# Token innermost in the one-hot rows, factors and scaled rows of an expert layer, and another order of units

## What was changed

Four tiles change their layout, so that the token stands innermost, and two constants are repeated to match: RUN = 8 tokens form a run. A call of onehot has now two instructions of 1024 elements in place of sixteen of 128, with two tensor operands in place of one tensor and one scalar for a partition. turnedh becomes bf16. scale and low_one_hot keep their instruction count and their number of elements. split_factors writes each part as a contiguous row. The reads follow: pick reads low_hot with a step of 128 elements, and spread reads its weights with a step of 8 elements and its moving columns with one of 16.

```diff
-        turnedh = sb("turnedh", [P, P])
+        turnedh = sb("turnedh", [P, P], BF16)
-        iotah = sb("iotah", [P, HI], BF16)
-        iotal = sb("iotal", [P, SPAN], BF16)
+        iotah = sb("iotah", [P, HI, RUN], BF16)
+        iotal = sb("iotal", [P, SPAN, RUN], BF16)
-        low_hot = sb("low_hot", [P, P, SPAN], BF16)
-        high_hot = sb("high_hot", [P, ONE_HOTS, CHUNK, HI], BF16)
-        scaled = sb("scaled", [P, SCALED, CHUNK, PARTS, SPAN], BF16)
+        low_hot = sb("low_hot", [P, SPAN, P], BF16)
+        high_hot = sb("high_hot", [P, ONE_HOTS, RUNS, HI, RUN], BF16)
+        scaled = sb("scaled", [P, SCALED, PARTS, SPAN, CHUNK], BF16)
-        factors = sb("factors", [P, P, PARTS], BF16)
+        factors = sb("factors", [P, PARTS, P], BF16)
...
-                        ins = mm(ps[:, k * SPAN:(k + 1) * SPAN], high_hot[:, use % ONE_HOTS, k, :], scaled[:, use % SCALED, k, a, :],
+                        ins = mm(ps[:, k * SPAN:(k + 1) * SPAN], high_hot[:, use % ONE_HOTS, k // RUN, :, k % RUN], scaled[:, use % SCALED, a, :, k],
...
-                shape = [P, P, SPAN]
-                v.tensor_tensor(full(low_hot), turnedl[:, :].unsqueeze(2).broadcast_to(shape),
-                                iotal[:, :].unsqueeze(1).broadcast_to(shape), ALU.is_equal).then_inc(low_ready, 1)
+                shape = [P, SPAN, P // RUN, RUN]
+                v.tensor_tensor(low_hot[:, :, :].rearrange("p l (n r) -> p l n r", r=RUN),
+                                turnedl[:, :].rearrange("p (n r) -> p n r", r=RUN).unsqueeze(1).broadcast_to(shape),
+                                iotal[:, :, :].unsqueeze(2).broadcast_to(shape), ALU.is_equal).then_inc(low_ready, 1)
...
-                v.tensor_tensor(full(picks), ps[:, :].rearrange("p (t l) -> p t l", l=SPAN), low_hot[:, at, :], ALU.mult).then_inc(drained["pick"], 1)
+                v.tensor_tensor(full(picks), ps[:, :].rearrange("p (t l) -> p t l", l=SPAN), low_hot[:, :, at].rearrange("p l t -> p t l"), ALU.mult).then_inc(drained["pick"], 1)
...
-                for k in range(CHUNK):
-                    t = CHUNK * n + k
-                    ins = v.tensor_scalar(high_hot[:, use % ONE_HOTS, k, :], iotah[:, :], turnedh[:, t:t + 1], None, ALU.is_equal)
+                for k in range(RUNS):
+                    at = slice(CHUNK * n + RUN * k, CHUNK * n + RUN * (k + 1))
+                    ins = v.tensor_tensor(high_hot[:, use % ONE_HOTS, k, :, :], turnedh[:, at].unsqueeze(1).broadcast_to([P, HI, RUN]),
+                                          full(iotah), ALU.is_equal)
...
-                shape = [P, CHUNK, PARTS, SPAN]
-                v.tensor_tensor(scaled[:, use % SCALED, :, :, :], low_hot[:, at, :].unsqueeze(2).broadcast_to(shape),
-                                factors[:, at, :].unsqueeze(3).broadcast_to(shape), ALU.mult).then_inc(scaled_ready, 1)
+                shape = [P, PARTS, SPAN, CHUNK]
+                v.tensor_tensor(scaled[:, use % SCALED, :, :, :], low_hot[:, :, at].unsqueeze(1).broadcast_to(shape),
+                                factors[:, :, at].unsqueeze(2).broadcast_to(shape), ALU.mult).then_inc(scaled_ready, 1)
```

Three small tiles are laid onto others (bestij and halvesi onto the tile hot, zrest onto zt), and split_places takes part in the bookkeeping of hot's readers for that. The units of layer 0 are numbered anew:

```diff
 def pair_of(n):
 
-    return n // 4, n % 4 // 2, n % 2
+    return 2 * (n // 8) + n % 4 // 2, n % 8 // 4, n % 2
```

All five plans are written anew. Two lines of SP's show the manner:

```diff
-    high:3.0 same:3.0 same:3.1 store0:3.0 stack0:3.0 res:3.0 same:3.2 same:3.3 table:3.0 out:1.0 out:2.0 out:3.0 out:3.1
+    store0:3.0 high:3.0 stack0:3.0 same:3.0 res:3.0 same:3.1 out:1.0 same:3.2 same:3.3 table:3.0 out:2.0 out:3.0 out:3.1
```

More of the change, by code:

```diff
@@ L83 @@
[L83 to L86, removed]
@@ L91 @@
[L91 to L95, removed]
@@ L96 @@
[L96 to L99, removed]
@@ L109 @@
[L109 to L112, removed]
@@ L113 @@
[L113 to L117, removed]
@@ new lines @@
+    max0:0.29/4 max0:0.30/2 max0:0.31/1 spread:0.3/5 spread:0.4/3 down:1.0/0 sim:1.0/42 nm0:0.0/5 sim:1.1/13 spread:0.5/0
+    sc0:0.0/2 sc0:0.1/4 spread:0.6/5 sc0:0.2/1 pv0:0.0 sc0:0.3/3 spread:0.7/0 sc0:0.4/2 pv0:0.1 mix:0.0 sc0:0.5/4 mix:0.1
+    sc0:0.6/5 pv0:0.2 sc0:0.7/1 table:1.0/3 sc0:0.8/0 pv0:0.3 sc0:0.9/2 table:1.1/4 sc0:0.10/5 pv0:0.4 sc0:0.11/1 sc0:0.12/0
+    sc0:0.13/2 pv0:0.5 sc0:0.14/3 table:1.2/5 sc0:0.15/4 pv0:0.6 sc0:0.16/1 pv0:0.7 sc0:0.17/0 table:1.3/2 sc0:0.18/3 pv0:0.8
+    sc0:0.19/4 table:1.4/5 sc0:0.20/1 pv0:0.9 sc0:0.21/0 table:1.5/3 sc0:0.22/2 pv0:0.10 sc0:0.23/4 table:1.6/1 sc0:0.24/5
@@ new lines @@
+    pv0:0.11 sc0:0.25/0 table:1.7/2 sc0:0.26/3 pv0:0.12 sc0:0.27/4 turnw:1.0/5 sc0:0.28/1 sc0:0.29/0 pv0:0.13 sc0:0.30/3
+    sc0:0.31/2 pv0:0.14 pv0:0.15 qkv0:1.0/45 ctx0:0.0/10 norm0:2.0/3 flip0:0.0/2 up:2.0/1 proj0:0.0/0 up:2.1/4 up:2.2/5 up:2.3/3
+    pick:1.0/2 pick:1.1/1 norm1:0.0/0 pick:1.2/4 max0:1.0/5 pick:1.3/3 max0:1.1/2 down:2.0/0 max0:1.2/1 qkv1:0.0/5 max0:1.3/4
+    pick:1.4/2 max0:1.4/3 pick:1.5/0 max0:1.5/1 sim:2.0/54 max0:1.6/2 qkv1:0.1/3 max0:1.7/0 qkv1:0.2/4 max0:1.8/5 sim:2.1/13
@@ new lines @@
+    max1:0.5/31 spread:1.7/2 nm0:1.0/0 mix:1.0 sc0:1.0/4 mix:1.1 sc0:1.1/3 nm1:0.1/2 sc0:1.2/0 table:2.0/1 sc0:1.3/5 table:2.1/4
+    sc0:1.4/3 pv0:1.0 sc0:1.5/0 pv0:1.1 sc0:1.6/5 pv0:1.2 sc0:1.7/1 table:2.2/3 sc0:1.8/4 table:2.3/0 sc0:1.9/2 pv0:1.3
+    sc0:1.10/5 pv0:1.4 sc0:1.11/1 turnw:2.0/4 sc0:1.12/3 table:2.4/2 sc0:1.13/0 table:2.5/5 sc0:1.14/1 pv0:1.5 sc0:1.15/4
+    pv0:1.6 sc0:1.16/3 sc0:1.17/0 pv0:1.7 sc0:1.18/2 table:2.6/1 sc0:1.19/4 table:2.7/5 sc0:1.20/3 pv0:1.8 sc0:1.21/0 pv0:1.9
@@ new lines @@
+    max0:2.11/1 down:3.0/2 max0:2.12/5 spread:2.0/0 max0:2.13/4 spread:2.1/3 max0:2.14/1 spread:2.2/2 max0:2.15/5 spread:2.3/0
+    max0:2.16/4 spread:2.4/3 max0:2.17/1 spread:2.5/2 max0:2.18/5 spread:2.6/0 max0:2.19/4 spread:2.7/3 max0:2.20/1 pv1:0.4
+    max0:2.21/2 mix:2.0 max0:2.22/5 mix:2.1 max0:2.23/0 table:3.0/4 max0:2.24/3 table:3.1/1 max0:2.25/2 pv1:0.5 max0:2.26/5
+    qkv1:1.0/0 max0:2.27/3 qkv1:1.1/4 max0:2.28/2 qkv1:1.2/1 max0:2.29/5 ctx1:0.1/0 max0:2.30/3 table:3.2/4 max0:2.31/2
+    table:3.3/1 max1:1.0/50 nm0:2.0/3 max1:1.1/24 table:3.4/1 sc0:2.0/5 table:3.5/3 nm1:1.0/0 sc0:2.1/2 max1:1.2/45 sc0:2.2/1
@@ new lines @@
+    spread:3.7/4 max0:3.30/1 max1:2.4/02 max0:3.31/5 mix:3.0 nm0:3.0/3 mix:3.1 sc0:3.0/4 max1:2.5/10 sc0:3.1/5 nm1:2.0/2
+    sc0:3.2/3 pv0:3.0 sc0:3.3/4 nm1:2.1/1 sc0:3.4/5 pv0:3.1 sc0:3.5/0 sc0:3.6/3 sc0:3.7/2 pv0:3.2 sc0:3.8/4 pv0:3.3 sc0:3.9/1
+    sc0:3.10/5 sc0:3.11/0 pv0:3.4 sc0:3.12/3 pv0:3.5 sc0:3.13/2 sc0:3.14/4 sc0:3.15/1 pv0:3.6 sc0:3.16/5 pv0:3.7 sc0:3.17/0
+    sc0:3.18/3 sc0:3.19/2 pv0:3.8 sc0:3.20/4 pv0:3.9 sc0:3.21/1 sc0:3.22/5 sc0:3.23/0 pv0:3.10 sc0:3.24/3 pv0:3.11 sc0:3.25/2
@@ L172 @@
+    left:0.2 topv:0.1 left:0.3 topi:0.1 left:0.4 topp:0.1 left:0.5 topw:0.1 left:0.6 max0:0.0 topl:0.1 max0:0.1 places:0.0
     max0:0.2 hs:1.0 left:0.7 max0:0.3 onehot:0.0 max0:0.4 onehot:0.1 max0:0.5 lowhot:0.0 match:0.0 max0:0.6 hs:1.1 max0:0.7
[L173 to L174 removed]
```

225 lines of the change are left out of this document (114 added, 111 removed).

## The computation

```python
x = L0_attn_x                                  # (4, 256, 256)
xn = _layernorm(x)
s = _L0_attn_ref(xn, ...)                      # 32 heads of 8, 8 key/value groups
g = _silu(_L0_ffn_ref(xn, ...))
x = x + s * g
xn = _layernorm(x)
s = _L1_attn_ref(xn, ...)                      # 16 heads of 16, causal, ALiBi slopes
g = _silu(_L1_ffn_ref(xn, ...))                # int8 product with a scale per token
x = x + s * g
```

```python
h = act(jnp.einsum('btd,cd->btc', hidden_states, W_up) + b_up)
h = jnp.einsum('btc,pc->btp', h, W_down) + b_down          # 128 channels
q = jnp.einsum('btp,rp->btr', h, W_q)                      # 8 heads, two halves
sim = jnp.einsum('pbthn,hkpn->pbthk', q, keys)
scores, idx = lax.top_k(sim, K_PER_HEAD)                   # 8 of 45 in each half
...                                                        # sums of pairs, 8 of 64
z = jnp.einsum('btd,bthkd->bthk', h, down_embed[indices])
z = act(z * jax.nn.softmax(sc, axis=-1))
out = jnp.einsum('bthk,bthkd->btd', z, up_embed[indices])  # 2048 experts
```

## Baseline

| | us |
|---|---|
| median of 3 runs | 780.41 |
| lowest and highest | 780.2, 782.55 |
| profiled execution | 779.2 |
| its span, from the first to the last instruction | 777.4 |
| granted TensorE clock, mean | 0.84 |

### Its profile

How to read it: one execution, slowest core, us unless ns; L and a number is a source line. 1 busy time by engine, 2 the same in 40 slices (tenths; PEclk the granted TensorE clock), 3 DMA queues, 4 the chain that set the end, 5 groups by cost and what they waited for, 6 DMA issues and landing times.

```text
span 777.4 us, 14444 instructions
## 1 busy us (share of the span) xinstructions
PE 592.7 (76%) x5498; PEld 368.0 (47%) x5511; DVE 583.1 (75%) x1917; ACT 248.1 (32%) x518; POOL 53.8 (7%) x43
## 2 busy tenths in 40 slices
PE   5924583498788656886968689888967677998997
PEld 4712462373376534642445468532545545513642
DVE  2899999998469999986258999997479995005332
ACT  3541010136552000065621321474411111364213
POOL 5031000003200000012100000212000000000000
PEclk9975695599999755798988899998979777999859
DMA  7332221002043200020062200030152000000000
GB/s 243 118 102 110 110 82 43 2 4 110 1 116 110 109 2 1 3 97 16 0 155 96 86 1 2 3 124 2 50 174 111 1 16 3 0 1 0 15 0 15
DMA packets 15159, 43.39 MB, mean 56 GB/s; under 512 B 3631, under 2 KB 10927, under 8 KB 11986
## 3 DMA queue, kind: packets, MB, share of 16 engines
q1 hardware_dynamic: 14694, 42.26, 16.4%
q10 hardware_dynamic: 396, 0.20, 0.1%
HBM read 39.11 MB, written 3.15 MB: 54 GB/s over the span
## 4 chain that ended last, share of the span: by engine, by line
DVE 57%; PE 27%; issue 8%; DMA 4%; ACT 3%; SPq 1%; ACTq 0%; DVEq 0%
DVE high_hot L1351 10%; DVE nmax L1381 7%; DVE scaled L1359 6%; PE outs L893 5%; PE experts L729 4%; PE turn L874 2%; DVE z L1330 2%; DVE picks L1328 2%; DVE topi L1244 2%; DVE left L1303 2%; PE turn L858 2%; DVE nwide L1390 2%; DVE shared L1312 2%; PE turn L649 2%; DMA shared<-scratchh 2%
## 5 line engine op out<-in xcount | busy, mean ns | idle before, releaser
L1151 ACT ACTIVATE probs<-turn 128x512 f32<-128x512 f32 x176 | 99.0, 597 | 84.4 <-PE turn L858 31.6
L807 PE MATMUL turn<-stackk,stackq 125*128 125x256 bf16 x256 | 59.8, 333 | 43.5 <-DVE nmax L1381 20.6
L1381 DVE TENSOR_REDUCE nmax<-turn 128x2 f32<-128x512 f32 x128 | 87.6, 689 | 6.9 <-PE turn L807 5.7
L1351 DVE TENSOR_SCALAR high_hot<-iotah,turnedh 128x128 bf16<-128x128 bf16 x512 | 91.6, 262 | 0.0
L893 PE MATMUL outs<-probs,v 128*32 128x512 f32 x256 | 70.4, 629 | 15.9 <-ACT probs L1151 10.4
L611 POOL TENSOR_TENSOR dots<-left,dots 128x512 bf16<-128x512 f32 x32 | 43.0, 1349 | 480.1 <-ACT dots L1039 480.1
L719 PE MATMUL turn<-scaled,high_hot 128*128 128x32 bf16 x1536 | 45.3, 183 | 40.2 <-DVE high_hot L1351 15.5
L719 PEld LDWEIGHTS turn<-scaled,high_hot 128*128 128x128 bf16 x1536 | 43.4, 101 | 49.2 <-issue 30.0
L729 PE MATMUL experts<-shared,dots 128*128 128x256 f32 x256 | 59.6, 393 | 4.0 <-DMA stackq<-nmaxT 2.6
L708 PE MATMUL turn<-dots,shared 128*128 128x32 bf16 x1536 | 44.7, 181 | 17.6 <-DVE nmax L1381 11.6
L1425 DVE RECIPROCAL rinv<-turn 128x32 f32<-128x32 f32 (+1 forms) x16 | 4.9, 304 | 68.7 <-PE turn L913 63.8
(11 more groups left out here) (179 smaller groups left out, 950.9 us busy)
## 6 DMA issues: line engine op xcount, KB each, us to landing
shared<-scratchh SPq DMA_DIRECT2D x16, 1024.0 KB, 4.9
shared<-w_up_table SPq DMA_DIRECT2D x4, 2048.0 KB, 8.8
stackq<-scratchq SPq DMA_DIRECT2D x12, 384.0 KB
scratchq<-parts SPq DMA_DIRECT2D x4, 384.0 KB, 2.6
stackk<-scratchk SPq DMA_DIRECT2D x12, 96.0 KB
xnext<-x SPq DMA_DIRECT2D x4, 256.0 KB, 2.9
wup<-w_wup SPq DMA_DIRECT2D x1, 1024.0 KB, 5.4
xres<-x SPq DMA_DIRECT2D x4, 256.0 KB, 10.4
```

Of the source, the lines that this page charges most:

```text
L807: ins = mm(ps[:, t * S:(t + 1) * S], stackq[r, m, t * P:(t + 1) * P], stackk[r, m // QUAD, :], start=True, stop=True)
L1151: fn(probs[:, at % PROBS, :], ps[:, :], ACT.Exp).then_inc(exp_done[layer], 1)
L1351: ins = v.tensor_scalar(high_hot[:, use % ONE_HOTS, k, :], iotah[:, :], turnedh[:, t:t + 1], None, ALU.is_equal)
L1381: v.tensor_reduce(nmax[:, :, m], ps[:, :].rearrange("p (t k) -> p t k", k=S), AX.X, ALU.max, negate=True)\
```

## Expected

DVE was taken to bound the four spread stretches until PE is longer; gains of 16, 12, 3 and 10 us there and 4 outside made 45 us, so 735 us. Its own range was 715 to 760, stated with rivals as 704 to 770.

## Timing with the edit

The edit saved 4.5% of the run time.

The changed kernel takes 746.16 us (743.43 to 748.88, 4 runs) where the kernel before takes 781.06 beside it: a ratio of 0.9551 [0.9508, 0.9594], 35 us less. 735 was forecast, so the direction and most of the size came, and a quarter of the gain did not.

A forecast was written before the change was run, and what follows sets the result against it.

The forecast's parts named there:

- The bound: In the four spread stretches DVE is busy nearly throughout; time taken from it is gained until PE is longer.
- the spread stretches: Four stretches, one per batch, 298 of 777 us, where the rewritten lines stand; to shorten by 16, 12, 3 and 10 us.
- The signs: What the profile after should show: the operations' forecast times, shorter stretches, DVE's share of the chain down, PE's up.
- DVE's prices: Rewritten DVE operations: one-hot instruction about 0.68 us, scaled 0.95, low_hot 2.31; gains 1.41, 0.80 and 2.2 us a call.
- The value between the bounds: Running cost of the three rewritten DVE operations: 0.53 ns an element, between 0.28 and 1.06.
- no change: Rival: rewritten DVE operations stay at 1.06 ns an element; one-hot gains 11 us, picks lose 14; about 781 us, chance 0.10.
- Picks: The product L1328 reads low_hot by single elements 256 bytes apart: +0.45 us for each of 32, from +0 to +0.45.
- Spread calls: PE's strided weights and moving columns: 48 loads of 1.35 us taken as doubled, +1.3 us a call, between 0 and +4.2.
- 4 outside: Outside the stretches, one-hot and low_hot gains less picks net 11 us; 4 counted, as DVE is not always the bound there.
- The moves: Spreads, mix and stores change places in the order of work; gains and waits taken to cancel, 0 with ±8 us.
- The slower one: Rival: strided weight loads cost 115 ns a pair, +4.2 us a call, PE bounds all stretches; 806 us, chance 0.13.
- The faster rival: Strided reads cost PE and DVE nothing, so DVE's savings count in full, 67 us; 713 us, chance 0.22.

The follow-up runs named there:

- both2c: The changed kernel with runs of two tokens instead of 8 or 16 in all four tiles, same instruction counts and order: 704.17 us, ratio 0.9031 to the kernel before.
- both4c: The changed kernel with runs of four tokens, so steps of 8 bytes for weights, columns and picks: 707.57 us, ratio 0.906 to the kernel before.
- both2_oldplans: Runs of two tokens in all four tiles, under the five plans and order of units of the kernel before: ratio 0.9016 to the kernel before.
- all_packed: The changed kernel with spread's weights and moving columns and the picks' product read side by side (wrong elements): 704.93 us, ratio 0.9032 to the kernel before.

## Review

### Why the prediction was right in sign and short in size

**The bound.** Right: DVE's time in the spread stretches was the time to be had, and PE took over. It did so in one stretch more than was said: the prediction kept DVE ahead in the second (67.6 to 64.2), and in the whole second batch of the changed kernel PE is busy for 143.82 us and DVE for 126.09. The signs came as listed (DVE's share of the chain down, PE's up).

**DVE's prices.** One-hot and scaled were right almost to the digit. An instruction of one-hot rows was put at 0.68 us and has a median of 684 ns (duration least, median, greatest, then starts and shapes):

```profile
L1356 DVE TENSOR_TENSOR high_hot<-turnedh,iotah x64: 675/684/1781, 71.4 to 622.5; 128x1024 bf16<-128x1024 bf16 x64
```

scaled was put at 0.95 and took 951; low_hot was put at 2.31, and three of its four take 2.28. The value between the bounds, half the f32 rate, was the right one, and "no change" falls.

**Picks.** Put at +0.45 us from L1404, measured +0.35. The row with single elements far apart was the right one to go by, and L1303 with its pairs the wrong one. At steps of 4 and 8 bytes the same product costs 683 and 682 ns (both2c, both4c), so it is the wide step that costs.

**Spread calls.** This is the term that was mis-sized. The prediction took +1.3 us a call, between 0 and 4.2, and it is +1.9: 3.24 us less 1.35. Put into the sum as it stood, with picks at +0.35, the stretches give 17, 12, −2 and 6 in place of 16, 12, 3 and 10: the third becomes a loss (PE 42.03 + 8 × 1.9 = 57.2 in 55.3 us) and the fourth is cut by PE (58.03 + 7 × 1.9 = 71.3 of 77.4), and in the second PE, at 53.75 + 8 × 1.9 = 69, passes the DVE. With 4 outside that is 37 in place of 45, 743 us by the median.

**Where the sum is still off.** That 743 lies near the measured time only because two further errors meet. The layout alone, which is what the sum prices, gave 17.4, 9.0, −2.1 and 3.1 us by batch: the first and the third as the corrected sum has them, the second and fourth 3 us less each, and nothing of the 4 us outside, which would fall into the batches too. In all it is 27 us in the profiled executions, and 22 by the ratio, not 37. Which waits kept the rest was not tried. The moves, put at 0 with ±8, are worth 8 us between those two executions and 13 by the ratios, at or beyond the end that I gave. The prediction argued that a spread call that PE must wait for costs the same in either order; the runs bear that out where the call is short (both2_oldplans). With calls of 3.3 us the order counted, and why is argued above, not shown. So the 735 came as near as it did because errors of either sign met: the layout's gain was put too high, and the order's, put at nothing, too low.

**The rivals.** The slower one named the right mechanism, strided reads on PE, at too high a price: 67 ns a pair and not 115, below the 97 from which it would have decided. The faster rival's condition is what all_packed and both2c made true; it came out at 704 to 705 where I had 713. The moves do not make that difference, since both2_oldplans keeps the old order and takes 702.04 us; what does is open. The no-change rival falls with DVE's prices; its own terms, 11 us gained and 14 lost, come to 783 rather than 781, and the slower rival's first stretch to 78.3 rather than 78.1, which moves neither.

### What to carry to other kernels

When a layout is turned so that one engine finds neighbours, make the run only as long as that engine needs, and look at how every other reader then steps. Here runs of two gave DVE all of its gain and left PE's reads at 4 bytes, and were worth 41 us more than runs of eight and sixteen. The new order of work had no worth of its own here; measure such a change together with the costs that it moves, and again when they change. If two suspected costs lie beside each other, taking away one can show almost nothing; the run without both is needed to clear or convict them.
